# Two-layer audio tower on one core: all five engines' stage orders and lags replaced

**Profile.** The page is one execution under the profiler, slowest core; times in us unless marked ns, Lnnn a source line. Parts: engine busy times, 40 slices in busy tenths (PEclk is TensorE's granted clock), DMA queues, the critical chain, the costliest instruction groups (busy, mean ns, idle before and its releaser), DMA issues.

```text
span 1052.7 us, 23966 instructions
## 1 busy us (share of the span) xinstructions
PE 927.2 (88%) x7913; PEld 729.8 (69%) x7915; DVE 783.7 (74%) x1714; ACT 713.3 (68%) x1249; POOL 248.4 (24%) x600
## 2 busy tenths in 40 slices
PE   8769799999999999999999999999999999887734
PEld 4547587778777777777787777877777777665412
DVE  5244777979697987879797978879797979675642
ACT  1124486778779596867788695968677886857470
POOL 2112213040504032230405041321404050410000
PEclk9899999999999999999999999999999999998965
DMA  3830312323232123223232321232232323201110
GB/s 87 199 43 17 46 51 38 85 31 89 31 77 41 31 72 46 62 31 89 31 89 31 76 43 31 68 47 64 31 89 31 89 32 74 37 3 52 30 50 10
DMA packets 50986, 57.24 MB, mean 54 GB/s; under 512 B 7666, under 2 KB 46604, under 8 KB 50956
## 3 DMA queue, kind: packets, MB, share of 16 engines
q1 hardware_dynamic: 50956, 56.86, 26.3%
HBM read 26.73 MB, written 4.24 MB: 29 GB/s over the span
## 4 chain that ended last, share of the span: by engine, by line
PE 43%; ACT 18%; DVE 18%; issue 17%; DMA 2%; SPq 1%; POOL 0%; DVEq 0%; ACTq 0%; POOLq 0%
PE bank L1032 10%; PE bank L825 7%; PE bank L862 6%; ACT gpr L765 5%; ACT fpr L742 3%; PE bank L1041 3%; PE pair L959 3%; DVE g_ext L1219 3%; PE bank L843 2%; PE pair L947 2%; PE bank L834 2%; ACT gpr L762 2%; DVE g_stats L1124 2%; PE bank L1009 1%; PE pair L941 1%
## 5 line engine op out<-in xcount | busy, mean ns | idle before, releaser
L616 POOL TENSOR_SCALAR_AFFINE_SELECT fpr<-fpr 96x192 f32<-96x192 f32 (+1 forms) x512 | 168.9, 369 | 122.8 <-ACT fpr L742 122.8
L759 ACT ACTIVATE gpr<-pair 128x1004 f32<-128x1004 f32 x128 | 127.4, 1009 | 90.2 <-PE pair L991 87.3
L1231 DVE SCALAR_TENSOR_TENSOR gpr<-gpr,nearb 128x1004 f32<-128x1004 f32 x128 | 158.4, 1279 | 33.9 <-ACT gpr L762 26.3
L1219 DVE TENSOR_REDUCE g_ext<-pair 128x4 f32<-128x1004 f32 x128 | 150.0, 1195 | 15.0 <-PE pair L959 15.0
L765 ACT ACTIVATE gpr<-gpr 128x1004 f32<-128x1004 f32 x128 | 129.5, 1069 | 5.2 <-DVE gpr L1231 5.0
L762 ACT ACTIVATE gpr<-gpr 128x1004 f32<-128x1004 f32 x128 | 128.0, 1038 | 0.0
L1032 PE MATMUL bank<-f_yt,w 128*128 128x251 f32 x512 | 119.9, 384 | 0.0
L627 POOL TENSOR_TENSOR g_hb<-g_h,row_go 128x512 f32<-128x512 f32 x16 | 20.3, 1270 | 396.5 <-DVE res L1304 396.5
L742 ACT ACTIVATE fpr<-pair 96x764 f32<-96x764 f32 x128 | 100.8, 814 | 5.7 <-PE pair L981 5.3
L1032 PEld LDWEIGHTS bank<-f_yt,w 128*128 128x128 f32 x512 | 95.0, 193 | 9.4
L991 PE MATMUL pair<-g_Q,g_K 128*128 128x251 f16 x512 | 77.3, 274 | 7.1 <-ACT gpr L759 5.1
(11 more groups left out here) (206 smaller groups left out, 2010.9 us busy)
## 6 DMA issues: line engine op xcount, KB each, us to landing
nearb<-near_scratch SPq DMA_DIRECT2D x32, 502.0 KB, 5.0
f_Q<-f_qh SPq DMA_DIRECT2D x32, 128.0 KB, 3.4
f_K<-f_kh SPq DMA_DIRECT2D x32, 128.0 KB, 3.8
g_Q<-g_qh SPq DMA_DIRECT2D x32, 128.0 KB, 3.5
g_K<-g_kh SPq DMA_DIRECT2D x32, 128.0 KB, 4.2
xs<-in_x SPq DMA_DIRECT2D x16, 128.0 KB
f_Q<-f_ql SPq DMA_DIRECT2D x16, 128.0 KB, 4.3
f_K<-f_kl SPq DMA_DIRECT2D x16, 128.0 KB, 4.6
```

The source lines that it names most:

```text
L616: ins = po.affine_select(out=t, in_=t, compare_op=ALU.is_ge, fill=0.0, base=base, pattern=[[0, 2], [step_, t.shape[2]]], channel_multiplie ...
L759: ac.activation(slots, sco.bank(stage)[:, :, 0:2 * T], ACT.Ln).then_inc(g_log.sem, 1)
L1219: ve.tensor_reduce(g.ext[:, :, 2 * n2:2 * n2 + 2].rearrange("p k j -> p j k"), sco.bank(stage)[:, :, 0:2 * T].rearrange("p h (k t) -> p h ...
L1231: ve.scalar_tensor_tensor(t, t, CLOSEST, shift[:, None, :].to_broadcast([P, 2, 2 * T]), ALU.max, ALU.subtract).then_inc(g_shift.sem, 1)
```

**Old kernel.**

| what | before |
|---|---|
| time, median of 3 runs (lowest, highest) | 1057.5 us (1057.04, 1057.59) |
| profiled execution: its own time; span of the profile | 1054.41 us; 1052.7 us |
| TensorE (PE) busy | 927.2 us, 88% |
| VectorE (DVE) busy | 783.7 us, 74% |
| ScalarE (ACT) busy | 713.3 us, 68% |
| GpSimd (POOL) busy | 248.4 us, 24% |
| one turn of the loop (`g_stats` of the chain at 439.61 and again at 497.64 us) | 58.03 us |
| granted TensorE clock, mean | 0.963 |

**Computes.**

```python
def reference(x, ...):                       # x: (16, 250, 256) float32
    h = _L0_tok_ref(x, ...)                  # 32-tap causal decay filter over tokens, then @Wv.T @Wo.T: 251 tokens
    h = h + _L0_attn_ref(_layernorm(h), ...) # 16 heads of 16; causal mask, every fourth key column dropped
    h = h + _L0_ffn_ref(_layernorm(h), ...)  # 256 -> 1024 relu, rounded to 8-bit floats, -> 256
    h = h + _L1_attn_ref(_layernorm(h), ...) # softmax(-sqrt(d2)), d2 = |q|^2 + |k|^2 - 2 q.k, at least 1e-12
    h = h + _L1_ffn_ref(_layernorm(h), ...)  # 8 experts by argmax, 100 places each, counted over all tokens in order
    return h
...
    d2 = jnp.maximum(q2[..., :, None] + k2[..., None, :] - 2.0 * qk, 1e-12)
    attn = jax.nn.softmax(-jnp.sqrt(d2), axis=-1)
```

**Change tried.** Only `PLAN` changes: order and lags of the stages on SyncE, GpSimd, ScalarE, TensorE and VectorE. The operations, the buffers and the transfers are the same, and so is the number of turns. The PSUM tile of a stage, which follows from the order, changes with it.

```diff
--- before.py
+++ after.py
@@ -73,35 +73,35 @@
 
 PLAN = {
     "sync": [("tok_x", 0), ("f_m", 1), ("g_q", 2), ("g_k", 2), ("g_ql", 2), ("g_kl", 2), ("g_sq", 2),
-             ("f_q", 0), ("f_k", 0), ("f_ql", 0), ("f_kl", 0), ("g_near", 2), ("g_nb", 2), ("out", 3)],
-    "gpsimd": [("f_x6", 2), ("f_x7", 2), ("g_r", 3), ("f_r", 1), ("f_x0", 1), ("f_x1", 1), ("f_x2", 1),
-               ("f_x3", 1), ("g_p", 2), ("f_x4", 1), ("f_x5", 1)],
-    "scalar": [("g_b5", 3), ("ff_a1", 2), ("g_e0", 3), ("ff_a2", 2), ("g_e1", 3), ("ff_a3", 2), ("g_e2", 3),
-               ("g_e3", 3), ("f_m", 1), ("g_d5", 3), ("g_s", 2), ("g_b6", 3), ("g_b7", 3), ("g_d6", 3),
-               ("f_b0", 1), ("f_b1", 1), ("g_t", 2), ("f_b2", 1), ("tok_s", 0), ("g_v0", 3), ("g_d7", 3),
-               ("f_b3", 1), ("g_q", 2), ("g_sqq", 2), ("g_k", 2), ("g_e4", 3), ("f_b4", 1), ("g_e5", 3),
-               ("g_e6", 3), ("g_e7", 3), ("f_v0", 1), ("g_sq", 2), ("f_b5", 1), ("f_b6", 1), ("tok_h", 0),
-               ("f_b7", 1), ("g_v1", 3), ("g_u", 3), ("f_v1", 1), ("g_b0", 2), ("f_t", 0), ("g_b1", 2),
-               ("g_o", 3), ("f_q", 0), ("g_b2", 2), ("g_d0", 2), ("f_k", 0), ("f_u", 1), ("g_t2", 3), ("g_b3", 2),
-               ("f_o", 1), ("g_m", 2), ("g_near", 2), ("g_b4", 2), ("f_t2", 1), ("route", 3), ("g_d1", 2),
-               ("g_d2", 2), ("g_d3", 2), ("g_d4", 2), ("ff_a0", 1)],
-    "tensor": [("f_a5", 1), ("ff_b", 2), ("g_b6", 3), ("f_m", 1), ("g_v0", 3), ("g_b7", 3), ("f_w", 1),
-               ("f_b0", 1), ("f_b1", 1), ("tok_s", 0), ("g_t", 2), ("f_b2", 1), ("g_q", 2), ("f_b3", 1),
-               ("g_k", 2), ("f_b4", 1), ("f_b5", 1), ("tok_h", 0), ("f_b6", 1), ("f_v0", 1), ("g_sq", 2),
-               ("g_v1", 3), ("f_b7", 1), ("g_w", 2), ("g_n0", 3), ("g_n1", 3), ("g_a0", 2), ("f_v1", 1),
-               ("g_u", 3), ("g_a1", 2), ("g_a2", 2), ("g_o", 3), ("g_a3", 2), ("f_t", 0), ("g_b0", 2),
-               ("f_n0", 1), ("g_b1", 2), ("g_a4", 2), ("f_n1", 1), ("f_q", 0), ("g_b2", 2), ("g_a5", 2),
-               ("f_k", 0), ("f_u", 1), ("g_a6", 2), ("g_t2", 3), ("g_a7", 2), ("f_o", 1), ("g_b3", 2),
-               ("moe0", 3), ("moe1", 3), ("g_near", 2), ("g_b4", 2), ("f_t2", 1), ("f_a0", 0), ("f_a1", 0),
-               ("count", 3), ("ff_a0", 1), ("f_a2", 0), ("g_b5", 2), ("ff_a1", 1), ("f_a3", 0), ("ff_a2", 1),
-               ("ff_a3", 1), ("f_a4", 0)],
-    "vector": [("g_d3", 3), ("f_a4", 1), ("f_a5", 1), ("ff_b", 2), ("g_s", 2), ("g_y", 2), ("f_w", 1),
-               ("g_d4", 3), ("g_d5", 3), ("g_d6", 3), ("g_d7", 3), ("g_q", 2), ("g_k", 2), ("tok_h", 0),
-               ("g_sq", 2), ("f_y", 0), ("g_w", 2), ("g_n0", 3), ("g_n1", 3), ("g_a0", 2), ("g_a1", 2),
-               ("g_a2", 2), ("g_a3", 2), ("g_o", 3), ("g_a4", 2), ("f_n0", 1), ("f_n1", 1), ("g_z", 3),
-               ("f_q", 0), ("g_a5", 2), ("f_k", 0), ("g_a6", 2), ("g_a7", 2), ("f_o", 1), ("g_m", 2), ("moe0", 3),
-               ("f_z", 1), ("moe1", 3), ("route", 3), ("f_a0", 0), ("f_a1", 0), ("count", 3), ("f_a2", 0),
-               ("g_d0", 2), ("f_a3", 0), ("g_d1", 2), ("g_d2", 2)],
+             ("f_q", 0), ("g_near", 2), ("g_nb", 2), ("f_k", 0), ("f_ql", 0), ("f_kl", 0), ("out", 3)],
+    "gpsimd": [("f_x3", 1), ("f_x4", 1), ("f_x5", 1), ("f_x6", 1), ("f_x7", 1), ("g_r", 2), ("f_r", 0),
+               ("g_p", 1), ("f_x0", 0), ("f_x1", 0), ("f_x2", 0)],
+    "scalar": [("g_d3", 3), ("ff_a0", 2), ("g_d4", 3), ("g_e0", 3), ("ff_a1", 2), ("g_b5", 3), ("ff_a2", 2),
+               ("ff_a3", 2), ("g_e1", 3), ("g_e2", 3), ("g_e3", 3), ("g_d5", 3), ("g_e4", 3), ("g_s", 2),
+               ("g_b6", 3), ("tok_s", 0), ("g_d6", 3), ("g_t", 2), ("g_b7", 3), ("f_m", 1), ("g_v0", 3),
+               ("g_e5", 3), ("g_q", 2), ("g_sqq", 2), ("g_k", 2), ("g_d7", 3), ("g_e6", 3), ("f_b0", 1),
+               ("f_b1", 1), ("g_e7", 3), ("g_sq", 2), ("tok_h", 0), ("f_b2", 1), ("g_v1", 3), ("f_b3", 1),
+               ("f_b4", 1), ("f_b5", 1), ("f_b6", 1), ("g_u", 3), ("f_b7", 1), ("f_v0", 1), ("g_b0", 2),
+               ("f_v1", 1), ("g_o", 3), ("g_b1", 2), ("f_t", 0), ("g_d0", 2), ("g_d1", 2), ("f_u", 1), ("f_q", 0),
+               ("g_m", 2), ("g_b2", 2), ("g_near", 2), ("g_t2", 3), ("f_o", 1), ("f_k", 0), ("g_b3", 2),
+               ("g_d2", 2), ("f_t2", 1), ("g_b4", 2), ("route", 3)],
+    "tensor": [("ff_b", 2), ("f_a2", 1), ("f_a3", 1), ("g_v0", 3), ("g_b6", 3), ("tok_s", 0), ("f_a4", 1),
+               ("f_a5", 1), ("g_t", 2), ("g_b7", 3), ("f_m", 1), ("g_q", 2), ("g_k", 2), ("tok_h", 0),
+               ("f_b0", 1), ("f_b1", 1), ("g_w", 2), ("f_b2", 1), ("f_b3", 1), ("g_sq", 2), ("g_v1", 3),
+               ("f_w", 1), ("f_b4", 1), ("g_n0", 3), ("f_b5", 1), ("g_n1", 3), ("g_a0", 2), ("g_a1", 2),
+               ("f_v0", 1), ("g_a2", 2), ("f_b6", 1), ("g_u", 3), ("f_b7", 1), ("g_a3", 2), ("g_o", 3),
+               ("g_b0", 2), ("g_a4", 2), ("f_v1", 1), ("g_a5", 2), ("g_b1", 2), ("f_n0", 1), ("f_n1", 1),
+               ("f_t", 0), ("g_a6", 2), ("g_a7", 2), ("f_u", 1), ("f_q", 0), ("g_b2", 2), ("f_o", 1),
+               ("g_near", 2), ("g_t2", 3), ("f_k", 0), ("g_b3", 2), ("moe0", 3), ("moe1", 3), ("g_b4", 2),
+               ("f_t2", 1), ("g_b5", 2), ("ff_a0", 1), ("count", 3), ("ff_a1", 1), ("ff_a2", 1), ("ff_a3", 1),
+               ("f_a0", 0), ("f_a1", 0)],
+    "vector": [("f_a2", 1), ("g_s", 2), ("f_a3", 1), ("g_y", 2), ("f_a4", 1), ("f_a5", 1), ("g_d5", 3),
+               ("g_d6", 3), ("g_q", 2), ("g_k", 2), ("g_d7", 3), ("tok_h", 0), ("g_sq", 2), ("f_y", 0),
+               ("g_w", 2), ("f_w", 1), ("g_n0", 3), ("g_n1", 3), ("g_a0", 2), ("g_a1", 2), ("g_a2", 2),
+               ("g_a3", 2), ("g_o", 3), ("g_a4", 2), ("g_a5", 2), ("f_n0", 1), ("f_n1", 1), ("g_a6", 2),
+               ("g_a7", 2), ("g_m", 2), ("g_z", 3), ("f_q", 0), ("f_o", 1), ("f_z", 1), ("f_k", 0), ("moe0", 3),
+               ("moe1", 3), ("route", 3), ("g_d0", 2), ("g_d1", 2), ("count", 3), ("g_d2", 2), ("g_d3", 2),
+               ("g_d4", 2), ("f_a0", 0), ("f_a1", 0), ("ff_b", 1)],
 }
 LAST = max(lag for plan in PLAN.values() for _, lag in plan)
 LAG = {eng: dict(plan) for eng, plan in PLAN.items()}
```

**After the run.** Change in run time: +1.3%.

The changed kernel took 1070.91 us (median of 4 runs, 1067.58 to 1074.14) against 1057.27 us before (1056.61 to 1057.59): ratio 1.013, 95% interval 1.0098 to 1.0161. It is slower by 13.6 us.

A forecast was written before the change was run, and what follows sets the result against it. The prediction took TensorE to bound the loop; 1.7 us of waits removed per turn, less 1.0 and 0.3 us new, gave net 0.4 us, 5 us in 13 turns: 1057.5 - 5 = 1052 us, range 1036 to 1068 us.

The forecast's parts named there:

- the sum: Whole kernel: about 1.7 us of waits removed per turn against 1.0 and 0.3 us new, net 0.4 us, 5 us in 13 turns.
- TensorE bounds the loop: Loop: TensorE busy 227.3 of 240 us, about 3.1 us idle per 58.0 us turn, at most 40 us to win.
- the waits at `g_near`, `g_q` and `f_b` and before `g_w`: TensorE's gaps in each turn: 0.7 and 0.5 us mostly go, half of another 1.1 us credited; about 1.7 us removed.
- crowded stretch of `g_s`, `g_y` and `f_m`: TensorE in each turn: `f_m` soon follows `f_a5` while VectorE has reductions, norm statistics and `g_y` to do; 1.0 us new wait.
- the strongest way to the other side: Loop: the crowded stretch of `g_s`, `g_y` and `f_m` costs 2.5 us per turn, giving 1072 us; slower by over 0.2% 0.34.
- TensorE's `g_v0`: Loop: it comes 2.8 us after `ff_b` starts, with three ScalarE exponentials of 1.07 us left; 0.3 us new wait per turn.
- the filling and draining turns: Both ends of the kernel, outside the loop: no gain or loss credited, with several us of doubt.

**Why the prediction was wrong.**

It forecast 1052 us with 0.54 for faster; the kernel took 1070.9 us and lies outside the range of 1036 to 1068 us.

The main cause, which no term of the sum had, is SyncE's list. The new list issues `near` and its broadcast `nearb` (1004 KB, to all partitions) ahead of `f_k`, `f_ql` and `f_kl`, the copies of the next item's queries and keys; the old one had them behind. The 128 KB of `f_kl` then land 9.5 us after their issue instead of 4.6 us, and the first score stage of the next item, `f_a0`, waits 1.8 us in every turn on TensorE, the engine that bounds the loop. After three of the twelve waits read, TensorE's granted clock fell as well, which cost another 1.65 us each time, 5.0 of the 9.3 us that the twelve turns lost. With only half of the broadcast moved behind `f_kl` the changed kernel took 1053.9 us against 1055.7 us of the kernel before on the same chip (ratio 0.9988, interval 0.9962 to 1.0014), at a clock of 1.00 in all twelve turns: the whole loss is that queue.

- That TensorE bounds the loop, with 3 us of a turn of 58 us idle and so 40 us at most to win, was right. What the forecast did not have is that a wait on TensorE can cost more than its length: the nine turns at full clock took 58.3 us, the three in which it fell 60.5 us, against 58.05 us before.
- That the waits at `g_near`, `g_q` and `f_b` and before `g_w` would go (1.7 us credited) was right, and too cautious. All are out of the list of waits; they were 24.1 us in the 600 us of the loop that were read, 2.3 us a turn.
- The crowded stretch of `g_s`, `g_y` and `f_m`, which was to cost 1.0 us and in the strongest way to the other side 2.5 us, cost 0.3 us; TensorE's `g_v0`, which was to wait 0.3 us, is in no list. That the strongest way to the other side gave 1072 us, near the 1070.9 us measured, is luck: its mechanism cost next to nothing. Small waits came at the token norms `g_sq` (0.5 us), at `ff_a0` (0.4 us) and at score tiles held by VectorE (0.3 us twice), and 0.2 us at `f_k`. All listed waits but that for `f_kl` sum to 1.9 us a turn against 2.8 us before. By the waits the compute orders thus gain 0.9 us a turn, where the sum had 0.4 us; how much of it becomes time is told below.
- That the filling and draining turns would cost the same was nearly right: they cost 1.4 and 2.4 us more, and each part has a wait for `f_kl` in it, of 2.2 and 1.7 us.
- The step that failed is the one that took the waits of the compute engines as the whole change and put the transfers at nothing without a word: no wait for a transfer stands in the sum. Their number and bytes are the same; their order is not, and for a small transfer that is the same as a change of length. In place of the 5 us won the runs show 13.6 us lost, by the 1.8 us wait for `f_kl` in every turn and the clock that fell behind some of them. The strongest way to the other side was sought on VectorE, and so was also the wrong one.

The forecast gain was there, but behind a second transfer. VectorE waits for the first 502 KB of `nearb` before `g_d0` (1.5 us a turn with the split in halves) and so comes late to the reduction of `f_a0`, at which TensorE stood 0.8 us a turn; that turn took 57.9 us. With that first half cut into two pieces of 251 KB, and no other edit, the kernel took 1045.5 us against 1055.9 us before, ratio 0.9913 (0.989 to 0.9937), with a turn of 57.4 us.

Why the new list puts `near` first is also shown: the changed order of VectorE needs it early. With SyncE's old list alone put back into the changed kernel it took 1149.2 us, and with the whole broadcast moved behind `f_kl` and `near` left in front 1101.4 us, since VectorE stood 7.9 and 5.0 us a turn for `nearb` and held up the bank of `count`, which TensorE needed next. So none of the three orders with the broadcast whole fits; of what was tried, only cutting it does.

The Trainium skill, page "DMA: Bandwidth & Descriptors", section "Queues, rings and completion order", states a rule that fits this: the transfers that SyncE issues go to one row of queues, and on each DMA engine "descriptors are consumed in ring order". The runs agree: `f_kl` landed 9.5, 7.0 and 4.6 us after its issue with 1004, 502 and 0 KB of the broadcast issued just ahead of it.

**What to carry to other kernels.**

A change "of order only" reorders the DMA queue too. Take the issuing engine's list first: for each transfer add what the bytes newly ahead of it cost (here 2.4 us for 502 KB) to its issue-to-landing time, and compare its landing with the stage that needs it. When two transfers that are both urgent meet in one queue, cut the big one and place the pieces by when each is used, rather than choosing which goes first. And in a loop bound by one engine, ask of every new wait whether that engine stands in it: half a microsecond there is 6.5 us in thirteen turns. Then look at the granted clock behind the wait: here it fell behind some waits of about 2 us, and the stages behind them took 1.65 us more.

**What the runs showed of the hardware that was not expected.**

A wait on TensorE was paid more than once. With SyncE's old list TensorE waited 5.3 us a turn for a bank, and the wait of 1.8 us for `f_kl` was gone, a difference of 3.5 us; yet the turn was 5.9 us longer than the changed kernel's. The busy time of TensorE made up the rest: from 54.9 us to 686.74 / 12 = 57.2 us a turn. In the window after such a wait the granted clock was 0.52, and eight matmuls took 3.71 us instead of 1.96 us. With the whole broadcast last, a wait of 2.3 us was enough for that: busy 680.64 / 12 = 56.7 us a turn, and a granted clock of 0.79 in this window:

```profile
512.00:518.00 6.00, 3.66 (x12) 2.72 (x12) 5.58 (x13) 3.38 (x6) 1.47 (x1) 0.79 0.19 70
```

In the changed kernel the wait lies at the edge. From 130 us on there are fourteen waits for `f_kl`. The granted clock fell to its lower level behind the three of over 2 us (2.17, 2.14 and 2.23 us) and behind one of 1.88 us, and it stayed at 1.00 behind the ten others, of 1.40 to 1.92 us. So a change of a few tenths in a wait decided over 1.65 us more. What sets the wait of 1.88 us apart from those of 1.87 and 1.92 us was not tried.

Two operations of GpSimd took nearly twice as long in their new places, with the same operands: the sum for the token norms 1156 ns before and 2115 ns after, and the one that adds a row to `g_h` 1271 and 2154 ns (medians of 16).

```profile
L632 POOL TENSOR_TENSOR sq<-g_kh,g_kl x16: 1154/2115/2202, 104.4 to 983.2; 128x512 f32<-128x512 f16 x16
L627 POOL TENSOR_TENSOR g_hb<-g_h,row_go x16: 1284/2154/2157, 121.4 to 1019.8; 128x512 f32<-128x512 f32 x16
```

In the turn read the first began at 457.74 us, 0.1 us after the start of one of VectorE's 1.20 us operations that read both `gpr` and `nearb`, and the second at 497.02 us, 0.2 us after the start of three of them in a row. TensorE's `g_sq`, which needs the result of the first, waited 0.5 us a turn. That the overlap is the cause was only argued from these times. The Trainium skill, page "SBUF — State Buffer", section "Who interferes with whom", says that a VectorE instruction with two SBUF inputs contends with a GpSimd instruction that reads SBUF; by that rule the longer times are what is to be expected, and no run here separates it from other causes.
